# Second expert weights resident in a ring slot, read at a register's offset by TensorE

### What is the reference?

```python
def layer(x, adj):
    x = x + gnn(layernorm(x), adj)      # a 4096x4096 adjacency times 4096x128
    x = x + ffn(layernorm(x))
    return x
# gnn, layer 0: scale * (adj @ x + beta * x) @ kernel + bias
# gnn, layer 1: where(adj < 1, exp(-(1/adj - 1)**2 / 0.5), 0) @ (x @ W + B)
def ffn(x):                             # top 2 of E = 8 experts
    vals, idx = top_k(x @ Wr + br, 2)
    w = softmax(vals)
    for e in range(8):                  # W1: 128x256, W2: 256x128 for each expert
        h = act(x @ W1[e] + b1[e])      # gelu in layer 0, relu in layer 1
        y += w_full[..., e] * (h @ W2[e] + b2[e])
    return y
```

### Which lines change?

The packed table is gone. The second weights of all eight experts of a layer (128x2048, one slot) are loaded into one slot of the ring, and TensorE reads each block's expert offset into a register to address its down product. The first weights and the second bias of a block come straight from the inputs in two transfers, in six buffers, and the first biases of all blocks of a group are selected on VectorE. The ring keeps 13 tiles in place of 14 between the layers. The second zero fill moves from tile 3 of pass 1 to tile 8.

```diff
-    NX, NW, NY = 6, 4, 5
+    NX, NB, NY = 6, 6, 5
...
-    LATE = [12, 13, 14, 15]
+    LATE = [13, 14, 15]
...
+        if u == 2 * T:
+            w_slot.append(free.pop(0))
+            free.append((w_slot[0][0], WEIGHTS))
...
-            def pack_weights(L):
-                v = wx_d[L].rearrange("(e p) c -> p e c", p=P)
...
+            def load_weights(L):
+                s, before = w_slot[L]
+                sp.wait_ge(prod, before + 1)
+                sp.dma_start(slots[s][:, :], W2d[L]).then_inc(w2_in, 16)
...
-                v = sp.value_load(eid[g][0:1, b:b + 1], min_val=0, max_val=(E - 1) * P)
-                sp.dma_start(wbuf[n % NW][:, :], wx_d[g // 2][bass.ds(v, P), :]).then_inc(wb_in[n % NW], 16)
+                v = sp.value_load(eid[g][0:1, b:b + 1], min_val=0, max_val=E - 1)
+                sp.dma_start(w1x[n % NB][:, :], W1d[g // 2].rearrange("p (e c) -> e p c", e=E)[bass.ds(v, 1), :, :].rearrange(
+                    "e p c -> (e p) c")).then_inc(w1_in[n % NB], 16)
+                sp.dma_start(b2x[n % NB][:, :],
+                             b2d[g // 2][bass.ds(v, 1), :].to_broadcast([P, D])).then_inc(b2_in[n % NB], 16)
...
             def experts(g):
-                weights_load(g, 0)
+                bias_load(g, 0)
+                bias_load(g, 1)
                 for b in range(NBLK):
-                    if b >= NW:
-                        results_store(g, b - NW)
-                    if b:
-                        weights_load(g, b)
+                    if b + 2 < NBLK:
+                        bias_load(g, b + 2)
+                    if b >= 2:
+                        results_store(g, b - 2)
...
-                if u == T + 4:
-                    pack_weights(0)
-                if u in (T + 2, T + 3):
+                if u in (T + 2, T + 8):
...
+            load_weights(0)
             experts(0)
-            pack_weights(1)
             experts(1)
-            for u in range(2 * T + NS, 4 * T):
+            for u in range(2 * T + NK, 4 * T):
                 load_unit(u)
+            load_weights(1)
...
+            def expert_of(g, b):
...
+                return pe.value_load(eio[g][0:1, b:b + 1], min_val=0, max_val=(E - 1) * H)
...
-                                               wbuf[n % NW][:, H + c * D:H + (c + 1) * D], start=c == 0, stop=c == 1)
+                                               W2[g // 2][:, bass.ds(v + c * D, D)], start=c == 0, stop=c == 1)
...
                     up(g, i + 1)
-                    down(g, i)
+                    after = expert_of(g, i + 2)
+                    down(g, i, now)
```

More of the change, by code:

```diff
@@ L27, in gnn_moe_two_layers @@
     NBLK = (2 * HW + E * (SL - 1)) // SL
-    WROW = 2 * H + D + 2
-    NX, NW, NY = 6, 4, 5
+    NX, NB, NY = 6, 6, 5
     NS = 14
@@ L38, in gnn_moe_two_layers @@
         ORDER[1] += [HT + i, i]
-    ORDER[1] += list(range(HT + KEEP, T)) + [10, 11] + LATE
-    ORDER[2] = list(range(KEEP)) + LATE + [10, 11] + list(range(HT, T))
+    ORDER[1] += list(range(HT + KEEP, T)) + [10, 11, 12] + LATE
+    ORDER[2] = list(range(KEEP)) + LATE + [10, 11, 12] + list(range(HT, T))
     UNITS = [(p, t) for p in range(4) for t in ORDER[p]]
@@ L43, in gnn_moe_two_layers @@
     kept.sort(key=lambda u: ORDER[2].index(UNITS[u][1]))
+    NK = len(kept)
+    WEIGHTS = "weights"
     slot_of, before_of, loads_of = [], [], []
@@ L46, in gnn_moe_two_layers @@
     loads = [0] * NS
+    w_slot = []
     for u, (p, t) in enumerate(UNITS):
-        if p == 2 and u - 2 * T < NS:
+        if u == 2 * T:
+            w_slot.append(free.pop(0))
+            free.append((w_slot[0][0], WEIGHTS))
+        if p == 2 and u - 2 * T < NK:
             s = slot_of[kept[u - 2 * T]]
@@ L75, in gnn_moe_two_layers @@
         XNR = sb("XNR", [P, HT, D])
-        wbuf = [sb(f"wbuf{s}", [P, WROW]) for s in range(NW)]
+        b2x = [sb(f"b2x{s}", [P, D]) for s in range(NB)]
+        w1x = [sb(f"w1x{s}", [P, H]) for s in range(NB)]
         xb = [sb(f"xb{s}", [P, 2, D]) for s in range(NX)]
@@ L139, in gnn_moe_two_layers @@
         eid = [sb(f"eid{g}", [P, NBLK], I32) for g in range(4)]
+        eio = [sb(f"eio{g}", [P, NBLK], I32) for g in range(4)]
+        b1r = [sb(f"b1r{L}", [P, E, 2]) for L in range(2)]
+        b1p = AG[:, 0:2 * NBLK * E].rearrange("p (c b e) -> p c b e", c=2, b=NBLK)
+        b1s = [sb(f"b1s{g}", [P, 2, NBLK]) for g in range(2)]
         bank = ctx.enter_context(nc.psum_tensor("bank", [P, 8, BK], F32))
@@ L144, in gnn_moe_two_layers @@
         ys_d = [nc.dram_tensor(f"ys_d{i}", (NBLK * SL, D), F32, kind="Internal").ap() for i in range(2)]
-        wx_d = [nc.dram_tensor(f"wx_d{i}", (E * P, WROW), F32, kind="Internal").ap() for i in range(2)]
-        W1d, W2d, b1d, b2d = [w1a, w1b], [w2a, w2b], [b1a, b1b], [b2a, b2b]
+        W1d, W2d, b2d = [w1a, w1b], [w2a, w2b], [b2a, b2b]
+        W2 = [slots[w_slot[L][0]] for L in range(2)]
         CH = (4, 4, 8, 8, 8)
@@ L190, in gnn_moe_two_layers @@
         eid_ready = sem("eid_ready")
-        packed = [sem("packed0"), sem("packed1")]
+        w2_in = sem("w2_in")
+        bias_step = sem("bias_step")
+        bias_ready = sem("bias_ready")
         x_sent = sem("x_sent")
         xb_in = [sem(f"xb_in{s}") for s in range(NX)]
-        wb_in = [sem(f"wb_in{s}") for s in range(NW)]
+        b2_in = [sem(f"b2_in{s}") for s in range(NB)]
+        w1_in = [sem(f"w1_in{s}") for s in range(NB)]
         px_ready = sem("px_ready")
@@ L264, in gnn_moe_two_layers @@
                   (brt[0][:, :], br.partition_broadcast(P)), (brt[1][:, :], bg.partition_broadcast(P)),
-                  (gb_bc[:, :], gate_bias.partition_broadcast(P)), (gam[:, :], gamma), (bet[:, :], beta_ln)]
+                  (gb_bc[:, :], gate_bias.partition_broadcast(P)), (gam[:, :], gamma), (bet[:, :], beta_ln),
+                  (b1r[0][:, :, :].rearrange("p e c -> p (e c)"), b1a),
+                  (b1r[1][:, :, :].rearrange("p e c -> p (e c)"), b1b)]
         block = ctx.enter_context(nc.Block())
@@ L277, in load_unit, with bias_load @@
                 s = slot_of[u]
-                if before_of[u] is not None:
+                if before_of[u] == WEIGHTS:
+                    sp.wait_ge(down_done, 2 * NBLK)
+                elif before_of[u] is not None:
                     sp.wait_ge(prod, before_of[u] + 1)
                 sp.dma_start(slots[s][:, :], adj_t[t * P:(t + 1) * P, HALF[p] * HW:(HALF[p] + 1) * HW]).then_inc(loaded[s], 16)
-            def pack_weights(L):
-                v = wx_d[L].rearrange("(e p) c -> p e c", p=P)
[L284 to L291, removed]
+            def load_weights(L):
+                s, before = w_slot[L]
+                sp.wait_ge(prod, before + 1)
+                sp.dma_start(slots[s][:, :], W2d[L]).then_inc(w2_in, 16)
+            def bias_load(g, b):
                 n = blk_no(g, b)
@@ L294, in weights_load @@
                     sp.wait_ge(eid_ready, g + 1)
[L295 to L299, removed]
-                v = sp.value_load(eid[g][0:1, b:b + 1], min_val=0, max_val=(E - 1) * P)
-                sp.dma_start(wbuf[n % NW][:, :], wx_d[g // 2][bass.ds(v, P), :]).then_inc(wb_in[n % NW], 16)
+                if n >= NB:
+                    sp.wait_ge(y_evac, n - NB + 1)
+                    sp.wait_ge(down_done, n - NB + 1)
+                v = sp.value_load(eid[g][0:1, b:b + 1], min_val=0, max_val=E - 1)
[3 more added lines that the diff above has]
+                             b2d[g // 2][bass.ds(v, 1), :].to_broadcast([P, D])).then_inc(b2_in[n % NB], 16)
             def results_store(g, b):
@@ L311, in experts @@
             def experts(g):
-                weights_load(g, 0)
+                bias_load(g, 0)
+                bias_load(g, 1)
                 for b in range(NBLK):
-                    if b >= NW:
-                        results_store(g, b - NW)
-                    if b:
-                        weights_load(g, b)
-                for b in range(NBLK - NW, NBLK):
+                    if b + 2 < NBLK:
+                        bias_load(g, b + 2)
+                    if b >= 2:
+                        results_store(g, b - 2)
+                for b in range(NBLK - 2, NBLK):
                     results_store(g, b)
@@ L342, in _ @@
                 load_unit(u)
-                if u == T + 4:
-                    pack_weights(0)
-                if u in (T + 2, T + 3):
-                    v = xs_d[u - T - 2].rearrange("(p s) d -> p (s d)", p=P)
+                if u in (T + 2, T + 8):
+                    v = xs_d[(u - T - 2) // 6].rearrange("(p s) d -> p (s d)", p=P)
                     z = hT[1][:, :, :].rearrange("p c d -> p (c d)")
@@ L425, in fetch_results @@
                     pool.wait_ge(rows_mm, NQ * (g - g % 2 + 2))
+                    pool.wait_ge(bias_ready, g - g % 2 + 2)
                     for s in range(NY):
@@ L515, in mask @@
                     dve.wait_ge(prod, u + 1)
-                elif k < NS:
+                elif k < NK:
```

(51 more changed lines are left out.)

### What does the profiler show before the change?

One profiled execution on the slowest core, in us unless ns is written; L12 is line 12 of the kernel. 1 busy time (PEld: TensorE's weight loads), 2 busy tenths in 40 slices (PEclk: granted clock), 3 DMA queues, 4 the chain that ended last, 5 costly groups with the idle time before them and its releaser, 6 DMA issues.

```text
span 979.7 us, 9283 instructions
## 1 busy us (share of the span) xinstructions
PE 734.2 (75%) x2720; PEld 431.6 (44%) x2720; DVE 516.6 (53%) x1030; ACT 496.8 (51%) x481; POOL 377.8 (39%) x311
## 2 busy tenths in 40 slices
PE   6999949999898438899756877788776898268600
PEld 2344425544487427764323323343322587257600
DVE  5300013657464115577979878998977354024312
ACT  0000003477754213379957999999999544123200
POOL 3000001188313774548480001211588015774175
PEclk9999979999899859999969989789799999779955
DMA  9799999358466878849825755457411267468532
GB/s 359 287 422 422 413 287 374 126 201 302 171 182 196 220 194 245 245 167 321 279 88 173 250 171 175 141 173 241 156 35 35 63 200 218 156 174 252 172 99 73
DMA packets 79428, 207.10 MB, mean 211 GB/s; under 512 B 13971, under 2 KB 44434, under 8 KB 64786
## 3 DMA queue, kind: packets, MB, share of 16 engines
q1 hardware_dynamic: 57938, 177.64, 52.9%
q0 software_dynamic: 8192, 16.79, 5.8%
q10 hardware_dynamic: 13248, 12.06, 4.2%
HBM read 177.88 MB, written 33.83 MB: 216 GB/s over the span
## 4 chain that ended last, share of the span: by engine, by line
PE 33%; ACT 17%; DVE 13%; issue 12%; POOL 12%; DMA 9%; SPq 3%; POOLq 1%; ACTq 0%; DVEq 0%
PE bank L1050 21%; POOL AG L432 6%; ACT slot L923 5%; ACT slot L925 5%; POOL xs_d L417 5%; ACT slot L930 5%; DMA wbuf<-wx_d 5%; PE bank L1146 5%; DVE slot L521 3%; PE bank L1156 3%; DVE slot L526 3%; SPq L340 2%; DMA slot<-in_adj_t 1%; PE bank L1134 1%; PE bank L1101 1%
## 5 line engine op out<-in xcount | busy, mean ns | idle before, releaser
L1050 PE MATMUL bank<-slot,XS 128*128 128x512 f32 x1024 | 479.5, 624 | 64.1 <-ACT slot L930 40.5
L1050 PEld LDWEIGHTS bank<-slot,XS 128*128 128x128 f32 x1024 | 199.7, 200 | 319.5 <-issue 244.7
L417 POOL DMA_INDIRECT xs_d<-XNR,sli x128 | 167.6, 1309 | 67.3 <-issue 37.8
L376 POOL TENSOR_TENSOR rs<-ve,nhalf 128x4 f32<-128x4 f32 (+1 forms) x29 | 41.7, 1437 | 380.7 <-DVE ve L477 380.6
L432 POOL DMA_INDIRECT AG<-ys_d,sli x128 | 154.2, 1205 | 69.1 <-issue 37.7
L526 DVE SCALAR_TENSOR_TENSOR slot<-slot 128x2048 f32<-128x2048 f32 x64 | 146.4, 2288 | 38.9 <-ACT slot L925 38.9
L943 ACT ACTIVATE hT<-bank,wbuf 128x256 f32<-128x256 f32 x184 | 77.3, 471 | 171.9 <-PE bank L1146 171.9
L923 ACT ACTIVATE slot<-slot,tiny 128x2048 f32<-128x2048 f32 x64 | 127.5, 1992 | 50.8 <-DVE slot L521 50.8
L521 DVE SCALAR_TENSOR_TENSOR slot<-slot 128x2048 f32<-128x2048 f32 x64 | 146.1, 2282 | 0.0
L930 ACT ACTIVATE slot<-slot,minus 128x2048 f32<-128x2048 f32 x64 | 127.2, 1988 | 2.0 <-DVE slot L526 2.0
L1146 PE MATMUL bank<-xT,wbuf 128*128 128x256 f32 x368 | 106.0, 413 | 29.1 <-DMA wbuf<-wx_d 28.7
(11 more groups left out here) (98 smaller groups left out, 351.6 us busy)
## 6 DMA issues: line engine op xcount, KB each, us to landing
slot<-in_adj_t SPq DMA_DIRECT2D x114, 1024.0 KB, 5.6
wbuf<-wx_d SPq DMA_DIRECT2D x92, 321.0 KB, 3.9
xb<-xs_d ACTq DMA_DIRECT2D x92, 128.0 KB, 3.2
ys_d<-yb SPq DMA_DIRECT2D x92, 128.0 KB, 2.7
xs_d<-hT SPq DMA_DIRECT2D x2, 2816.0 KB, 21.3
xs_d<-XNR,sli POOLq DMA_INDIRECT x128
AG<-ys_d,sli POOLq DMA_INDIRECT x128
out_x<-X SPq DMA_DIRECT2D x8, 256.0 KB, 2.4
```

The lines of the kernel that those rows point to most:

```text
L417: pool.indirect_dma_start(out=xs_d[g % 2], out_offset=bass.IndirectOffsetOnAxis(ap=sli[g][:, k, j:j + 1], axis=0), in_=XNR[:, j, :], in_of ...
L1050: ins = nc.tensor.matmul(bank[:, 4 * (p % 2) + b, :], XS[:, t, :], slots[s][:, b * BK:(b + 1) * BK], start=i == 0, stop=i == T - 1)
```

### How fast was the old version?

| what | value |
|---|---|
| time, median of 3 runs | 977.14 us (973.58 to 981.19) |
| the profiled execution: its time | 981.44 us |
| its span | 979.7 us |
| TensorE products busy | 734.2 us (75%) |
| VectorE busy | 516.6 us (53%) |
| ScalarE busy | 496.8 us (51%) |
| GpSimd busy | 377.8 us (39%) |
| chain that ended last: share of the weight block loads | 5% |
| weight block loads: count, size, time to landing | 92, 321 KB, 3.9 us |

### Did it help?

New time over old: 0.969, so faster.

The changed kernel takes 947.75 us (947.36 to 948.36, 4 runs) against 978.93 us (973.58 to 981.19, 4 runs) for the kernel before: a ratio of 0.969, with a 95% interval of 0.9646 to 0.9733. That is 31 us less. The span of the profiled execution went from 979.7 to 946.4 us, 33.3 us less.

The account below looks back on a forecast made before the run. The prediction took TensorE's waits at the second adjacency pass's start and for expert-block weights as setting the end: 977 - 14 - 18 + 10 (register loads) = 955 us, range 932 to 986 us.

Parts of the forecast that it names:

- The start of pass 1: Start of the second adjacency pass: nearly all of TensorE's 14.6 us wait behind a late tile comes back, 14 us.
- the packing's 16 us of issue: SyncE at the start of the second adjacency pass: dropping the weight packing frees about 16 us of issue.
- the five more loads between the two fills: SyncE in the second adjacency pass: five more loads between the zero fills, so six go out at about 105 us.
- The blocks: Expert blocks of both layers: some 18 of TensorE's 28.7 us (12.8 and 15.9) of waiting for packed weights return.
- fewer bytes and deeper buffers: Expert blocks: 192 KB instead of 321 KB each, six buffers instead of four, asked for about one block earlier.
- The register on TensorE: TensorE's queue, 92 blocks: the register load mostly hides behind the up products; about 0.1 us a block shows, 10 us.
- the way to a slower kernel: Rival: TensorE cannot run past its register load, 0.7 us a block, 64 us, about 1009 us; slower by over 1%: 0.19.
- What the prediction called little: The bias selection on VectorE and one kept tile fewer should cost little; no size given.

### Why was the prediction right in its direction and low in its size?

The forecast was 955 us with a range of 932 to 986 us, a gain of 22 us made up of 14 us from the start of pass 1 (the second pass over the adjacency), 18 us from the expert blocks, and 10 us lost to a register load on TensorE. Measured were 947.75 us and a gain of 31 us.

**The main cause.** Two waits went away. One is the packing of the weights, which SyncE had issued at the start of pass 1 in front of adjacency tiles that TensorE was about to need: 14.6 us of TensorE's waiting, gone. The other is the loop through four weight buffers in the blocks of groups 1 and 3 (the second expert step of each layer), which had set 2.76 us a block where TensorE needs 1.98 us: these two groups became 9.3 and 11.3 us shorter, from 61.0 and 60.7 us. Both were undone in the old kernel, one after the other: with one more weight buffer, and two row buffers fewer, it took 963.35 us against 983.34 us (ratio 0.981), and with the packing issued eight tiles later as well 943.61 us against 980.8 us (ratio 0.9615), where the whole change has 0.969. That kernel keeps the packed table and its 321 KB loads, and has no weights in the ring and no register on TensorE. So the two things that the change is about, the second weights in a ring slot and their address in a register, were not needed for the gain; they are how it came to need no packing and to have room for six buffers.

**The start of pass 1: right in size, half right in its reason.** The prediction expected nearly all of 14.6 us back, 14 us; the first transposes of group 0 came 15.1 us earlier. It credited both the packing's 16 us of issue and the five more loads between the two fills. The packing is enough. With the fills moved next to each other again the changed kernel kept its ratio (0.9688) and had no wait there; with the packing kept and only the fills parted, the old kernel still waited 8.7 of the 14.6 us. The prediction also saw only the time of issue. The trace adds a second effect of the packing: for 19 us the DMA engines were fully busy with 250 GB/s where they moved 419 GB/s after. How much of the wait came from the late issue of the tile, at 134.89 us, and how much from the slow transfers, no run separates.

**The blocks: right place, sized too low, the cause not separated.** The prediction took 18 of the 28.7 us that TensorE waited for weights, and named fewer bytes and deeper buffers together. Groups 1 and 3 gave 20.6 us and group 0 another 3.0 us. The depth is enough alone: with five buffers and the old 321 KB loads the two groups were 50.6 and 48.6 us long, a little shorter than the 51.7 and 49.4 us of the change. The changed kernel with four buffers, so with fewer bytes and with each load issued ahead of a store rather than behind it, had them at 56.2 and 54.8 us, about half way, in the fastest of six executions; its median left the kernel at a ratio of 0.9824. The landing of a load hardly changed with the fifth buffer (4.5 us against 4.3 us); it was only asked for sooner.

**The register on TensorE: this step failed.** The prediction gave it 0.1 us in each of 92 blocks, 10 us, and saw 0.7 us a block as the way to a slower kernel. In steady blocks nothing shows: up products start every 1.97 to 1.98 us with the register load in the queue and without it. With the register on TensorE left out, so that every block uses the second weights of expert 0, the kernel took 945.77 us against 980.8 us (ratio 0.9648), against 0.969 with it; the intervals overlap, and the difference of the two ratios is 4 us. What the traces show of a cost is at a group's start, where TensorE has little else to work on: 0.85 to 1.12 us at three of the four groups, about 3 us in all. The 0.81 us read on SyncE stood there again after the change, but were not the price on an engine that has products queued ahead of the load.

**What the prediction called little was not nothing.** From the last up product of group 1 to the first of group 3, passes 2 and 3 and group 2, the changed kernel took 6.3 us longer (449.6 us against 443.3 us). The forecast had no term for one kept tile fewer and for the selection of the biases. They cannot be all of it: the old kernel with the fifth buffer and the late packing keeps all 14 tiles and has no such selection, and it took 447.0 us there. What these 6.3 us are made of stays open. The second load issue for each block, for which the forecast had no term either, made SyncE's round through a block 2.14 us long, more than TensorE's 1.98 us; within the 23 blocks of group 3 TensorE waited only 0.8 us for first weights.

### What carries over to other kernels?

Before a wait for a transfer is put down to its size, follow one buffer round: from its release through the in-order queue that issues the next load to the landing; if that way is longer than the blocks in between, one more buffer can give what a redesign of the transfer gives, as it did here (50.6 and 48.6 us for the two groups, against 51.7 and 49.4 us). Transfers that are needed late should not stand in an in-order queue ahead of those that are needed soon: issued eight tiles later, in the old kernel with five weight buffers, the same packing left TensorE a wait of 1.2 us in place of 15.1 us. When a redesign brings both in passing, make the two small edits in the old kernel before the redesign is credited.

### What did the runs show of the hardware that was not expected?

A DMA issue can hold its queue far longer than the usual 0.33 us: the second part of the first zero fill held SyncE for 17.94 us in the changed kernel. The packing of the second weights held it for 6.97 us in the kernel before, at tile 4, and for 19.47 us at tile 12 in the kernel that issued it later. The same kind of transfer held it longer when more tile loads had been put out just ahead of it. That the queue was full is the reading of this; no run tested it.

A full DMA busy share says little of the rate: 250 GB/s before and 419 GB/s after both showed as a share of about 1.0 in the same 19 us.

A register load in front of a product on TensorE's queue left no mark on the pace of blocks that kept TensorE busy (1.98 us). Two of them ahead of the first up product of a group left 0.85 to 1.12 us at three of the four groups, where TensorE had run dry.
